# Row maxima of the attention scores as rows of the stacked q, with one matmul per key block, in a fused image-and-text kernel

**Trace summary.** The page is one execution under the profiler, slowest core; times in us unless marked ns, Lnnn a source line. Parts: engine busy times, 40 slices in busy tenths (PEclk is TensorE's granted clock), DMA queues, the critical chain, the costliest instruction groups (busy, mean ns, idle before and its releaser), DMA issues. The chain is left out here.

```text
span 5680.1 us, 106746 instructions
## 1 busy us (share of the span) xinstructions
PE 4929.2 (87%) x29773; PEld 2797.0 (49%) x29773; DVE 4366.9 (77%) x9915; ACT 3699.5 (65%) x6819; POOL 1829.0 (32%) x1049
## 2 busy tenths in 40 slices
PE   7989999989999989999989999678887887887886
PEld 2226666656666656666656666333333333333332
DVE  2018777778777777777778777379999999999997
ACT  4536666667666666666667666476766766766764
POOL 0001011001111001111010011067778778778775
PEclk9989999999999999999999999789999999999998
DMA  9964333333333333333333333157767667777675
GB/s 107 111 71 57 50 51 48 46 49 52 50 51 47 47 49 50 51 50 45 51 48 47 50 51 48 16 211 264 256 253 261 249 248 259 257 253 260 246 263 199
DMA packets 355958, 692.09 MB, mean 122 GB/s; under 512 B 44407, under 2 KB 290080, under 8 KB 355712
## 3 DMA queue, kind: packets, MB, share of 16 engines
q1 hardware_dynamic: 355712, 689.37, 51.7%
HBM read 523.03 MB, written 11.26 MB: 94 GB/s over the span
## 5 line engine op out<-in xcount | busy, mean ns | idle before, releaser
L731 ACT ACTIVATE arena<-ps 128x394 f32<-128x394 f32 (+1 forms) x2048 | 906.9, 494 | 853.2 <-PE ps L646 851.5
L1160 POOL TENSOR_TENSOR arena<-arena 128x916 f32<-128x916 f32 x512 | 1115.2, 2188 | 448.4 <-DMA arena<-rows_bc 436.1
L1488 DVE TENSOR_TENSOR_SCAN ps<-ps,arena 128x458 f32<-128x458 f32 x1024 | 1080.7, 1100 | 97.3 <-ACT ps L1410 63.8
L836 DVE TENSOR_REDUCE arena<-ps 128x2 f32<-128x394 f32 (+1 forms) x2048 | 1053.1, 553 | 10.3 <-PE ps L625 10.1
L521 POOL TENSOR_SCALAR arena<-arena 128x788 bf16<-128x788 f32 x128 | 108.4, 847 | 2840.0 <-DVE arena L811 2840.0
L1410 ACT ACTIVATE ps<-arena 128x456 f32<-128x456 f32 x1024 | 647.2, 643 | 481.5 <-DVE ps L1488 477.6
L644 PE MATMUL ps<-arena 96*128 96x197 bf16 (+1 forms) x4096 | 821.0, 255 | 127.8 <-DVE arena L851 120.7
L646 PE MATMUL ps<-arena 128*128 128x197 bf16 (+1 forms) x4096 | 816.5, 253 | 0.0
L1286 PE MATMUL ps<-arena,ident 128*128 128x458 f32 x1024 | 534.1, 605 | 292.3 <-DVE arena L1496 292.1
L1496 DVE TENSOR_TENSOR arena<-ps,arena 128x458 f32<-128x458 f32 x1024 | 589.9, 616 | 0.0
L625 PE MATMUL ps<-arena 96*128 96x197 bf16 (+1 forms) x4096 | 563.0, 256 | 21.8 <-DMA arena<-arena 8.9
(11 more groups left out here) (229 smaller groups left out, 7969.6 us busy)
## 6 DMA issues: line engine op xcount, KB each, us to landing
arena<-rows_bc SPq DMA_DIRECT2D x512, 916.0 KB, 4.5
arena<-arena SPq DMA_DIRECT2D x1536, 98.5 KB, 4.2
arena<-in_x SPq DMA_DIRECT2D x192, 196.0 KB, 19.0
out<-arena SPq DMA_DIRECT2D x32, 128.0 KB
rows_bc<-arena SPq DMA_DIRECT2D x64, 57.2 KB
out<-arena SPq DMA_DIRECT2D x32, 101.0 KB
arena<-in_txt SPq DMA_DIRECT2D x32, 32.0 KB, 4.0
arena<-in_L_tok_qkv_w SPq DMA_DIRECT2D x4, 192.0 KB
```

The lines of the kernel that those rows point to most:

```text
L731: sc.activation(probs[0:KT[t], ap, t, 2 * j:2 * j + 2].rearrange("p b n -> p (b n)"), ps[0:KT[t], 2 + j, 0:2 * NT], ACT.Exp).then_inc(sems ...
L836: dve.tensor_reduce(negmax[0:KT[t], ap, t, 2 * j:2 * j + 2], ps[0:KT[t], j, 0:2 * NT].rearrange("p (b n) -> p b n", b=2), AX.X, ALU.max, n ...
L1160: pool.tensor_tensor(flat(inp[:, n % DEEP]), flat(du[:, par]), bcrep[:, n % RING, 0], ALU.mult).then_inc(sems["m_inp"], 1)
L1488: dve.tensor_tensor_scan(ps[:, 2 + k, 0:S2], ps[:, k, 0:S2], inp[:, n % DEEP, k], 0.0, ALU.mult, ALU.add).then_inc(sems["m_scan"], 1)
```

**Starting point.**

| | us |
|---|---|
| median of 3 runs | 5693.39 |
| profiled execution, its own time | 5681.82 |
| its span | 5680.1 |
| TensorE busy in the span | 4929.2 (87%) |
| VectorE busy | 4366.9 (77%) |
| ScalarE busy | 3699.5 (65%) |
| GpSimd busy | 1829.0 (32%) |

**Task.**

```python
for i in range(DEPTH):                                    # 4 layers
    y = layernorm(h, ln1_w[i], ln1_b[i])
    q, k, v = split_heads(y @ qkv_w[i] + qkv_b[i])         # 8 heads, hd = 16
    attn = softmax(einsum('bhnd,bhmd->bhnm', q, k) * scale, axis=-1)
    o = einsum('bhnm,bhmd->bhnd', attn, v)
    h = h + (merge_heads(o) @ proj_w[i] + proj_b[i])
    y = layernorm(h, ln2_w[i], ln2_b[i])
    h = h + (gelu(y @ fc1_w[i] + fc1_b[i]) @ fc2_w[i] + fc2_b[i])
...
h = concatenate([layernorm(h, norm_w, norm_b), txt], axis=1)
h = h + mamba(_layernorm(h))        # conv, softplus, scan over 16 states, both directions
h = h + ffn(_layernorm(h))          # two lower-triangular products along the features
```

**Change tried.** The 12 rows of the maxima (3 parts x 4 heads) are transposed into partitions 96 to 127 of PSUM, copied to SBUF there as before, and then copied by VectorE, with a broadcast over four heads, into rows 96 to 127 of the stacked q. The selector of the heads is written once into the same rows of the stacked k by GpSimd. The keys matmul contracts over all 128 rows, and the second matmul is gone. The order in `ticks` is another one. In the last stage some steps of `BETWEEN` move, three waits change with them, and the store is issued in two steps.

```diff
@@ mrow, TensorE
-                        done(pe, "a_mrows", u, i - 1)
+                        done(pe, "a_mcopied", u, i - 1)
                         for tt in range(2):
-                            last = pe.matmul(ps[0:32, 7, tt * P:tt * P + KT[tt]], mparts[0:KT[tt], ap, tt, :],
+                            last = pe.matmul(ps[KROWS:P, 7, tt * P:tt * P + KT[tt]], mparts[0:KT[tt], ap, tt, :],
@@ keys, TensorE
-                            pe.matmul(o, ks[:, HG * g + hh, b * NT + t * P:b * NT + t * P + KT[t]],
-                                      qs[:, HG * g + hh, b * NT:(b + 1) * NT], start=True, stop=False)
-                            last = pe.matmul(o, msel[:, hh, 0:KT[t]], mrows[:, ap, 0:NT], start=False, stop=True)
+                            last = pe.matmul(o, stack[:, par, HG * g + hh, 1, b * NT + t * P:b * NT + t * P + KT[t]],
+                                             stack[:, par, HG * g + hh, 0, b * NT:(b + 1) * NT], start=True, stop=True)
@@ mrow, VectorE
                         done(dve, "a_mT", u, i)
-                        done(dve, "a_keys", u, 2 * (2 * (i - 2) + 1) + 1)
-                        dve.tensor_copy(mrows[0:32, ap, 0:NT], ps[0:32, 7, 0:NT]).then_inc(sems["a_mrows"], 1)
+                        dve.tensor_copy(mrows[KROWS:P, ap, 0:NT], ps[KROWS:P, 7, 0:NT]).then_inc(sems["a_mcopied"], 1)
+                        done(dve, "a_keys", shift(u, -2), 15)
+                        done(dve, "a_mcopied", u, i)
+                        dve.tensor_copy(stack[KROWS:P, par, HG * g:HG * g + HG, 0, b * NT:(b + 1) * NT],
+                                        mrows[KROWS:P, ap, 0:NT].rearrange("p (a n) -> p a n", a=1).broadcast_to((P - KROWS, HG, NT))).then_inc(
+                                            sems["a_mrows"], 1)
@@ ticks, the new list (cur: this round, tail: the round before, prep: the round after)
+            scores 0,0,1; max 0; p_var; keys -1,3,0; t_fc2; scores 0,1,0; mrow 0; norm -1,2; keys -1,3,1; p_qk;
+            scores 0,1,1; p_res; fold; values -1,3; max 1; keys 0,0,0; scores 0,2,0; keys 0,0,1; mrow 1; norm -1,3;
+            scores 0,2,1; max 2; keys 0,1,0; t_proj; keys 0,1,1; scores 0,3,0; values 0; mrow 2; p_sq; p_v; t_sq;
+            norm 0; keys 0,2,0; t_var; scores 0,3,1; t_rstd; keys 0,2,1; values 1; scores 1,0,0; max 3; norm 1;
+            t_fc1; mrow 3; values 2
@@ BETWEEN, last stage
-        BETWEEN = (("k_yn", "gate", "su3"),
-                   ("k_res", "f_center", "dt", "n_sq"),
-                   ("load", "cvd", "f_sq"),
-                   ("dbc", "f_var", "f_rs", "dbc_cp"),
-                   ("n_var", "sd_exp", "n_rs", "f_norm"),
-                   ("spill", "xz2", "f_1", "sd_ln", "n_norm"),
-                   ("txt", "f_gelu", "z_tanh", "tables", "sd_err"),
-                   ("z_half", "sd_cor", "sd3", "f_2", "n_txt", "n_bias"),
-                   ("f_add", "z_gate", "du"),
-                   ("f_T", "xz0"),
+        BETWEEN = (("k_yn", "gate", "su3", "n_sq"),
+                   ("k_res", "f_center"),
+                   ("load", "f_sq", "f_var", "f_rs"),
+                   ("dt", "cvd", "f_norm"),
+                   ("dbc", "dbc_cp", "n_var", "n_rs"),
+                   ("spill", "xz2", "f_1", "sd_exp"),
+                   ("n_norm", "f_gelu", "z_tanh", "tables", "sd_err"),
+                   ("txt", "z_half", "sd_ln", "sd_cor", "f_2"),
+                   ("n_txt", "n_bias", "f_add", "z_gate", "sd3"),
+                   ("f_T", "xz0", "du"),
                    ("xz1", "f_cp", "cv0"),
-                   ("k_center", "store", "cv1"),
+                   ("k_center", "store0", "cv1"),
                    ("k_sq",),
-                   ("k_var", "su_exp"),
+                   ("k_var", "su_exp", "store1"),
```

More of the change, by code:

```diff
@@ L297, in early_fusion @@
         bias = carve(8)
-        msel = carve(HG, P, dt=BF16)
         L1W, L1B, L2W, L2B, PB, F2B, F1B = 0, 1, 2, 3, 4, 5, 6
@@ L313, in early_fusion @@
             sem(n_)
-        for n_ in "a_scores a_max a_hi a_res a_mid a_lo a_mT a_mrows a_keys a_exp a_pv a_sums a_logsum a_rsum a_out".split():
+        for n_ in "a_scores a_max a_hi a_res a_mid a_lo a_mT a_mcopied a_mrows a_keys a_exp a_pv a_sums a_logsum a_rsum a_out".split():
             sem(n_)
@@ L338, in ticks @@
         def ticks(prep, tail, old, cur=True, fold=False, sq=False):
-            if tail:
-                yield "keys", -1, 3, 0
-                yield "values", -1, 2, 0
             if cur:
@@ L348, in ticks @@
                 yield "p_var", 1, 0, 0
+            if tail:
+                yield "keys", -1, 3, 0
             if old:
@@ L352, in ticks @@
                 yield "scores", 0, 1, 0
-            if tail:
-                yield "keys", -1, 3, 1
-            if cur:
                 yield "mrow", 0, 0, 0
@@ L358, in ticks @@
                 yield "norm", -1, 2, 0
[L359 to L398, removed]
@@ new lines, in ticks @@
+                yield "keys", -1, 3, 1
+            if prep:
+                yield "p_qk", 1, 0, 0
+            if cur:
+                yield "scores", 0, 1, 1
+            if prep:
+                yield "p_res", 1, 0, 0
+            if fold:
+                yield "fold", 0, 0, 0
+            if tail:
+                yield "values", -1, 3, 0
+            if cur:
+                yield "max", 0, 1, 0
+                yield "keys", 0, 0, 0
+                yield "scores", 0, 2, 0
+                yield "keys", 0, 0, 1
+                yield "mrow", 0, 1, 0
@@ new lines, in ticks @@
+            if tail:
+                yield "norm", -1, 3, 0
+            if cur:
+                yield "scores", 0, 2, 1
+                yield "max", 0, 2, 0
+                yield "keys", 0, 1, 0
+            if tail:
+                yield "t_proj", -1, 0, 0
+            if cur:
+                yield "keys", 0, 1, 1
+                yield "scores", 0, 3, 0
+                yield "values", 0, 0, 0
+                yield "mrow", 0, 2, 0
+            if sq:
+                yield "p_sq", 2, 0, 0
@@ new lines, in ticks @@
+            if prep:
+                yield "p_v", 1, 0, 0
+            if tail:
+                yield "t_sq", -1, 0, 0
+            if cur:
+                yield "norm", 0, 0, 0
+                yield "keys", 0, 2, 0
+            if tail:
+                yield "t_var", -1, 0, 0
+            if cur:
+                yield "scores", 0, 3, 1
+            if tail:
+                yield "t_rstd", -1, 0, 0
+            if cur:
+                yield "keys", 0, 2, 1
+                yield "values", 0, 1, 0
@@ L400, in layers @@
+            if prep:
+                yield "scores", 1, 0, 0
+            if cur:
+                yield "max", 0, 3, 0
+                yield "norm", 0, 1, 0
+            if tail:
+                yield "t_fc1", -1, 0, 0
+            if cur:
+                yield "mrow", 0, 3, 0
+                yield "values", 0, 2, 0
         def layers(eng, prefetch, fold_prep, fold_tail, rnd, chain_only, run=lambda u, steps: None):
@@ L507, in _ @@
                 pool.memset(vaug, 1.0).then_inc(s_ones, 1)
-                pool.memset(msel, 0.0).then_inc(s_sel, 1)
-                pool.wait_ge(s_sel, 1)
+                pool.wait_ge(s_ones, 1)
+                pool.memset(stack[KROWS:P].rearrange("p a h s n -> p (a h s n)"), 0.0).then_inc(s_sel, 1)
                 for part in range(3):
[L511 to L514, removed]
+                    for b in range(2):
+                        for g in range(2):
+                            pool.wait_ge(s_sel, 4 * part + 2 * b + g + 1)
+                            sel = stack[KROWS:P, b, HG * g:HG * g + HG, 1]
+                            pool.affine_select(out=sel, in_=sel, compare_op=ALU.not_equal, fill=1.0, base=-HG * part,
+                                               pattern=[[-1, HG], [0, T2]], channel_multiplier=1).then_inc(s_sel, 1)
                 def split(u):
@@ L536, in _ @@
                            "a_scores a_mT a_keys a_pv")
-                pe.wait_ge(s_sel, 4)
+                pe.wait_ge(s_sel, 13)
                 pe.wait_ge(s_ones, 1)
@@ L760, in _ @@
             def _(dve):
-                credit(dve, "p_normed p_qk_out p_v_out t_added t_normed t_done a_max a_hi a_res a_mid a_lo a_mrows a_sums a_out")
+                credit(dve, "p_normed p_qk_out p_v_out t_added t_normed t_done a_max a_hi a_res a_mid a_lo a_mcopied a_mrows a_sums a_out")
                 for z in (negmax, mparts, mrows):
@@ L954, in early_fusion @@
                  "sd_ln", "sd_err", "sd_cor", "sd3", "du")
-        POST = ("gate", "f_center", "f_sq", "f_var", "f_rs", "f_norm", "f_1", "f_gelu", "f_2", "f_add", "f_T", "f_cp", "store")
-        BETWEEN = (("k_yn", "gate", "su3"),
-                   ("k_res", "f_center", "dt", "n_sq"),
-                   ("load", "cvd", "f_sq"),
-                   ("dbc", "f_var", "f_rs", "dbc_cp"),
-                   ("n_var", "sd_exp", "n_rs", "f_norm"),
```

(34 more changed lines are left out.)

**Forecast.** TensorE was taken to bound the layers before, VectorE after, at about 22.0 us a round: 1.4 us x 128 = 180 us gained. With 20 us from the last stage, 5693 - 180 - 20 = about 5490 us, between 5340 and 5650.

**After the run.** Slower: a run takes 3.5% more time than it did.

The changed kernel takes 5878.66 us (median of 4 runs, 5872.15 to 5888.37) against 5688.43 us for the kernel before in the same comparison: 1.0346 times as long, 95% interval 1.0294 to 1.0398. The profiled execution took 5873.03 us, its span is 5871.3 us.

The account below looks back on a forecast made before the run.

Parts of the forecast that it names:

- TensorE's saving, 32 matmuls x 0.087 = 2.8 us a round: Transformer layers: dropping the second matmul of every key block saves 2.8 us a round; TensorE alone would need 20.6 us.
- TensorE sets the pace before, its instructions without gaps: Layers of the kernel before: TensorE, busy 21.86 of 23.42 us a round, is the limit, its instructions following without gaps.
- The copies, 4 x 0.5 us on VectorE, which then becomes the limit at 21.5 us a round: Layers: four copies of 4 x 197 bf16 elements add 2.0 us a round to VectorE's 19.47 us, making it the limit.
- The longer chain of the maxima adds waits, and the new order keeps them near 0.5 us: Layers: maximum, split, transpose, copy, spread, keys adds waits; other work placed between keeps them near 0.5 us.
- The way to a slower time that was named: Layers: 0.9 us copies fill VectorE, short stalls grow, round 24.3 us, about 5800 us; slower by over 1%: chance 0.10.
- The last stage, 20 us to be won: Last stage: VectorE busy 1758 of 1900 us, so moving steps wins at most 142 us of gaps; 20 us counted.

**Why the prediction was wrong.**

The main cause: in the changed kernel GpSimd's split of the next q and k into bf16 parts runs while VectorE splits the maxima of step 1, and GpSimd holds VectorE up at a point of the round where TensorE has nothing else queued. Two operations of VectorE that take 0.17 us elsewhere take 0.69 and 1.63 us, each ending when GpSimd's operation of 0.88 or 1.68 us ends, and TensorE waits 2.4 us in nearly every round. With GpSimd's split cut to 8 of its 394 columns the changed kernel took 5592 us instead of 5879 (0.9836 of the kernel before instead of 1.0346), while the same cut in the kernel before changed nothing (0.9989, interval 0.9970 to 1.0008), although there too it took the stretching away (one cast from 479 to 172 ns in the mean).

The Trainium skill, "SBUF — State Buffer", section "SBUF: two separate sides", calls the port pair that VectorE and GpSimd share an exclusive lock and "not a bandwidth split", held for a whole instruction. This trace agrees for the two stretched operations, with VectorE's ends 0.01 and 0.02 us behind GpSimd's; why the cast just ahead of them kept its 0.16 us stays open.

Behind that wait stands a second cost: after it TensorE's granted clock falls from 1.00 to 0.50, the lower of its two levels (1.2 instead of 2.4 GHz), for about 6.5 us, and four matmuls of the projection take 2.88 instead of 1.56 us. Filling the wait with 26 useless matmuls a round made the changed kernel 176 us faster (5703 us, 1.0017), with the wait for VectorE as it was; in the kernel before 11 such matmuls gave 53 us. The second cost does not hang on the long wait alone: with the split cut short the clock fell all the same, and 12 idle matmuls a round on top of the cut took the time from 0.9836 to 0.9597 of the kernel before.

| time over that of the kernel before | kernel before | changed kernel |
|---|---|---|
| as it is | 1 | 1.0346 |
| GpSimd's split cut short | 0.9989 | 0.9836 |
| TensorE's wait filled | 0.9882 | 1.0017 |
| both | not run | 0.9597 |

Point by point:

- **TensorE's saving, 32 matmuls x 0.087 = 2.8 us a round: right in size, as far as shown.** 4096 matmuls are gone, each 0.087 us apart as before. With the split cut short and TensorE's waits filled with idle matmuls a round is 22.4 to 22.5 us, close to the 22.0 us forecast, and the time 0.9597, where 5490 of 5693 us would be 0.964. A part of that closeness is the clock, which fell in the kernel before too: with its own wait filled its rounds take 23.4 and 23.7 us in turn. Between these two runs the change is worth about 1.1 us a round, where 1.4 was forecast, and 170 us in all (5418 against 5588 us).
- **TensorE sets the pace before, its instructions without gaps: misread.** In the round that was read TensorE waits 0.21, 0.97 and 0.24 us for VectorE, 1.4 of 23.4 us. The chain of the maxima already ended in a wait there.
- **The copies, 4 x 0.5 us on VectorE, which then becomes the limit at 21.5 us a round: oversized, and not the limit.** One copy of 4 x 197 bf16 elements takes 0.365 us. In one round of the changed kernel VectorE is busy 22.30 of 26.36 us, and 2.0 us of that is stretching.
- **The longer chain of the maxima adds waits, and the new order keeps them near 0.5 us: the step that failed.** Between 700 and 3500 us TensorE's main waits for VectorE rose from 168 us in 112 rounds (106.1 + 33.3 + 28.5), 1.5 us a round, to 432 us in 105 rounds (288.2 + 76.3 + 53.0 + 14.2), 4.1 us a round. These 2.6 us eat the 2.8 us saved, and the lower clock makes a loss of it: the layers take 206.7 us more, 1.6 us a round. I summed VectorE's busy time and did not lay GpSimd's two operations over VectorE's list in the new order, although the prediction itself named such a stretching in the kernel before, a cast of 1.4 us beside siblings of 0.17 us. Its cost was nil there because TensorE had work queued at that point.
- **The clock: left out.** No term of the sum priced it. The round that was read, 23.42 us, is of the short kind at the full clock; by the starts of one VectorE operation (the rests of k) most rounds of the kernel before take 23.7, 25.1, 23.7 and 26.6 us in turn, 24.8 us in the mean, and in the longer ones the projection ran at the lower clock. In the changed kernel, with less work on TensorE and more waits, the projection runs at the lower clock in every round looked at (2.46 to 2.88 us for its four matmuls between 1900 and 2150 us, 1.56 us at the upper clock), and most rounds take 25.4, 26.3 and 26.8 us in turn.
- **The way to a slower time that was named** (VectorE full, its stalls growing) had the right stall but the wrong weight: the copy was not the slow part, and the 5879 us, near the 5800 us that it named, came from the stall moving onto TensorE's path and from the clock, which it did not have. That its number is near is partly luck.
- **The last stage, 20 us to be won: right in direction.** It takes 2021 instead of 2059 us, 37 us less. The 20 us were a guess within the 142 us of gaps, and no run takes the new steps of that stage apart.
- **Not seen:** writing the selector into the stacked k, one memset of 10.6 us and 12 operations of 1.7 us on GpSimd, which lets the layers begin 22 us later.

My first theory was that the old order would cure the loss. That fell: with the old list of steps and the new matmul the kernel took 6006 us. There the copy to the heads comes late on VectorE and the keys wait 1.98 us for it, with the lower clock behind them (it is stretched there too, from 0.37 to 0.76 us). Moving the split of the maxima ahead of the operation that starts GpSimd gave 64 us only (5815 us), as GpSimd then stretched the copy to four heads from 0.37 to 1.39 us. Whether another order keeps GpSimd's two operations beside VectorE's PSUM work alone was not tried, nor was the old order with the split cut short, nor the new order with the old matmuls. So it is shown that the split beside VectorE's work in SBUF turned this change into a loss, but not what the order and the longer chain would each cost without it. The cuts leave work out and the idle matmuls add some, so they are measurements and not versions to use.

**What to carry to other kernels.**

Before taking work from TensorE, lay GpSimd's SBUF operations over VectorE's list as the new order places them: a stretched operation costs nothing where TensorE has work queued, and all of its length, with a slower clock behind it, where it doesn't. Here the matmuls taken away gave their full worth only where TensorE's clock stayed up as well (0.9597 of the kernel before, against 0.9836 with the wait shortened alone); a run with idle matmuls in the wait tells the wait and the clock apart. Read several rounds before one is taken as the base of a sum: the one read here was 1.4 us under the mean of four. When a stretching is moved, look at what it meets next.

**What the runs showed of the hardware that was not expected.**

- With GpSimd's split cut short, waits of 0.41, 0.24 and 0.51 us within 2.3 us, none of them long, were followed by the lower clock in the round read (granted clock 0.50, projection 2.88 us; 859 ns in the mean of one of its matmuls between 700 and 3500 us). With 6 idle matmuls ahead of two of these waits the projection took 1.56 us (522 ns in the mean).
- Added work made the kernel faster: with 26 idle matmuls a round the granted clock was 0.97 between 1000 and 3000 us, against 0.89 and 0.88 in the two halves of that stretch in the changed kernel without them.
- A broadcast copy of 788 bf16 elements within SBUF takes 0.365 us for either image, less than the 0.371 us of the 197-element copy out of PSUM beside it; it can be held up by GpSimd (1.39 us). It then ended 0.22 us behind GpSimd's operation, where operations on 8 columns ended 0.01 to 0.02 us behind.
- VectorE's cast out of PSUM (0.37 us) was not stretched beside the GpSimd operation that held up the copy within SBUF.
